# Metaformer layer on eight cores: batch statistics of the second image on ScalarE and VectorE's products, convolution input from a shifted copy of x

### Which function is being tuned?

```python
def _ln_c(v, eps=1e-6):                       # norm over the channels, per pixel
    m = jnp.mean(v, axis=1, keepdims=True)
    s = jnp.var(v, axis=1, keepdims=True)
    return (v - m) / jnp.sqrt(s + eps)

def _L0_conv_ref(x, W):                       # x (n, 128, 56, 56)
    t = x.reshape(n, 2, 64, 56, 56).sum(axis=1)
    t = t.reshape(n, 32, 2, 56, 56)
    tp = jnp.pad(t, ((0, 0), (1, 1), (0, 0), (0, 0), (0, 0)))
    w1 = jnp.stack([tp[:, i:i + 32] for i in range(3)], axis=1)
    w1 = jnp.roll(w1, SHIFT, axis=5)          # SHIFT = 1
    wp = jnp.pad(w1, ((0, 0), (0, 0), (0, 0), (0, 0), (0, 0), (1, 1)))
    w2 = jnp.stack([wp[..., l:l + 56] for l in range(3)], axis=5)
    out = jnp.einsum('nijmplo,jimlk->njpok', w2, W)
    t5 = out.transpose(0, 2, 3, 1, 4).reshape(n, 56, 56, 128)
    t5 = jnp.roll(t5, SHIFT, axis=1)
    return t5.transpose(0, 3, 1, 2)

def _L0_ffn_ref(x, W, V, gamma, beta):
    Wx = jnp.einsum('bti,hi->bth', x, W)
    flat = Wx.reshape(B * T, H)
    mean = jnp.mean(flat, axis=0)             # over all images and pixels
    var = jnp.var(flat, axis=0)
    Wx = ((flat - mean) * jax.lax.rsqrt(var + BN_EPS) * gamma + beta).reshape(B, T, H)
    def step(yt, wx_t):
        yt = jax.nn.sigmoid(wx_t + yt @ V.T)
        return (yt, yt)
    _, ys = jax.lax.scan(step, y0, jnp.swapaxes(Wx, 0, 1))
    return jnp.swapaxes(ys, 0, 1)

x = x + _L0_conv_ref(_ln_c(x), L0_conv_W)
t = _to_tokens(x)                             # (128, 3136, 128)
t = t + _L0_ffn_ref(_ln_t(t), L0_ffn_W, L0_ffn_V, L0_ffn_gamma, L0_ffn_beta)
x = _from_tokens(t, x)
```

### What was edited?

- The host also hands over a copy of x moved by one row and one column (cyclically), and the convolution's branch reads it. So the pieces need no row from before, the copy that wrapped a column on ScalarE and the copy of a row go, and the spread of the first norm is one product instead of two. The padded rows are 57 wide with one zero column shared between neighbouring rows, and every tap has 56 columns.
- The statistics of z of the first image of a pair are still taken by VectorE. Those of the second image are made of two sums: ScalarE squares its z in place at the end of its tick and accumulates the squares, and VectorE's second norm, now a three-operand instruction, accumulates its products over both images, whose mean goes through the projection once at the end.
- After the pipeline some more small steps join the two kinds of sums.

```diff
-PADW = W + 2
+ROWP = W + 1
+XHW = ROWS * ROWP + 2
...
 LAG_NORM = 13
-LAG_WRAP = 14
...
-        folded = carve(PLSLOTS * (H + 1) * W).rearrange("p (s r w) -> p s r w", s=PLSLOTS, w=W)
+        folded = carve(PLSLOTS * TOK).rearrange("p (s t) -> p s t", s=PLSLOTS)
...
-        zstat = carve(AGG * TPI * 2 * 6).rearrange("p (n k) -> p n k", k=6)
-        zturn = carve(TURNS * 3).rearrange("p (n k) -> p n k", k=3)
+        zstat = carve(AGG * TPI * 6).rearrange("p (n k) -> p n k", k=6)
+        zpart = carve(2 * 2 * AGG * TPI).rearrange("p (b k n) -> p b k n", b=2, k=2)
+        zturn = carve(2 * TURNS).rearrange("p (k n) -> p k n", k=2)
+        zfirst = carve(2 * TURNS).rearrange("p (n k) -> p n k", k=2)
...
-        xhl = carve(XHSLOTS * 2 * ROWS * PADW // 2).bitcast(F16).rearrange("p (k a r w) -> p k a r w", k=XHSLOTS, a=2, w=PADW)
-        XS1 = 4 * TN + (PLSLOTS * (H + 1) + PUSLOTS * H) * W + 2 * TOK
+        xhl = carve(XHSLOTS * 2 * XHW // 2).bitcast(F16).rearrange("p (k a n) -> p k a n", k=XHSLOTS, a=2)
...
+        def padded(t, a):
+            return xhl[:, t.n % XHSLOTS, a, 0:ROWS * ROWP].rearrange("p (r w) -> p r w", w=ROWP)[:, :, 1:ROWP]
         def low_at(t):
-            return FOLDED + (t.pair % PLSLOTS * (H + 1) + ROWS * t.g + 1) * W
+            return FOLDED + t.pair % PLSLOTS * TOK + TN * t.g
...
-                at_least(sp, s_xn, (p - PLSLOTS) * TPI + min(last + 1, TPI))
+                at_least(sp, s_xn, (p - PLSLOTS) * TPI + last)
...
-                                 pair_tokens(p)[i, 0:HALF, first * TN:last * TN]).then_inc(s_low[k][p % PLSLOTS], 16)
+                                 pair_tokens(rb, p)[i, 0:HALF, first * TN:last * TN]).then_inc(s_low[k][p % PLSLOTS], 16)
...
-                t = Step(j, LAG_WRAP)
-                if t.live:
-                    act.wait_ge(s_xl, t.n + 1)
-                    v = xhl[:, t.n % XHSLOTS]
-                    act.copy(v[:, :, :, 1:2], v[:, :, :, PADW - 1:PADW]).then_inc(s_wrap, 1)
...
-                    act.copy(xhl[:, t.n % XHSLOTS, 0, :, 2:PADW], normed(t)).then_inc(s_xh, 1)
+                    act.copy(padded(t, 0), normed(t)).then_inc(s_xh, 1)
...
-                t = Step(j, LAG_SUMS)
-                if t.live and t.g == TPI - 1:
-                    act.wait_ge(s_fold, t.n + 1)
-                    low = folded[:, t.pair % PLSLOTS]
-                    act.copy(low[:, 0:1, :], low[:, H:H + 1, :]).then_inc(s_wrapped_row, 1)
...
+                t = Step(j, LAG_STATS)
+                if t.live:
+                    turn, k = t.n // (AGG * TPI), t.n % (AGG * TPI)
+                    if k == 0:
+                        at_least(act, s_turn, turn - 1)
+                    act.wait_ge(s_z, 2 * (t.n + 1))
+                    ins = act.activation(zbank[1][:, 0:TN], zbank[1][:, 0:TN], ACT.Square,
+                                         accum_out=zpart[:, turn % 2, 1, k:k + 1])
+                    ins.then_inc(s_zsq, 1)
...
-                dve.wait_ge(s_fold, (t.pair + 1) * TPI)
-                dve.wait_ge(s_wrapped_row, t.pair + 1)
-                dve.tensor_tensor(normed(t), folded[:, t.pair % PLSLOTS, ROWS * t.g:ROWS * (t.g + 1), :],
-                                  normed(t), ALU.mult).then_inc(s_xn, 1)
+                dve.wait_ge(s_fold, t.n + 1)
+                dve.tensor_tensor(rbank[:, 0:TN], folded[:, t.pair % PLSLOTS, TN * t.g:TN * (t.g + 1)],
+                                  rbank[:, 0:TN], ALU.mult).then_inc(s_xn, 1)
...
-                dve.tensor_tensor(xhl[:, t.n % XHSLOTS, 1, :, 2:PADW], normed(t),
-                                  xhl[:, t.n % XHSLOTS, 0, :, 2:PADW], ALU.subtract).then_inc(s_xl, 1)
+                dve.tensor_tensor(padded(t, 1), normed(t), padded(t, 0), ALU.subtract).then_inc(s_xl, 1)
...
+                turn, at = t.n // (AGG * TPI), t.n % (AGG * TPI)
+                if at == 0:
+                    at_least(dve, s_turn, turn - 1)
                 v = xs[:, t.pair % XSLOTS, :, TN * t.g:TN * (t.g + 1)]
-                dve.tensor_tensor(v, v, ubank[:, :, 0:TN], ALU.mult).then_inc(s_u, 1)
+                ins = dve.scalar_tensor_tensor(v, v, 1.0, ubank[:, :, 0:TN], ALU.mult, ALU.mult,
+                                               accum_out=zpart[:, turn % 2, 0, at:at + 1])
+                ins.then_inc(s_u, 1)
             def batch_stats(t):
                 at = t.n % (AGG * TPI)
                 if at == 0:
                     at_least(dve, s_agg, t.n // (AGG * TPI))
-                for i in range(2):
-                    dve.wait_ge(s_z, 2 * t.n + i + 1)
-                    dve.bn_stats(zstat[:, 2 * at + i, :], zbank[i][:, 0:TN]).then_inc(s_bn, 1)
-            def join_stats(t):
+                dve.wait_ge(s_z, 2 * t.n + 1)
+                dve.bn_stats(zstat[:, at, :], zbank[0][:, 0:TN]).then_inc(s_bn, 1)
+            def join_first(t):
                 if t.n % (AGG * TPI) == AGG * TPI - 1:
                     turn = t.n // (AGG * TPI)
-                    dve.wait_ge(s_bn, 2 * t.n + 2)
-                    dve.bn_aggr(zturn[:, turn, 1:3], zstat[:, :, :].rearrange("p n k -> p (n k)")).then_inc(s_agg, 1)
+                    dve.wait_ge(s_bn, t.n + 1)
+                    dve.bn_aggr(zfirst[:, turn, :], zstat[:, :, :].rearrange("p n k -> p (n k)")).then_inc(s_agg, 1)
+            def join_sums(turn):
+                dve.wait_ge(s_zsq, (turn + 1) * AGG * TPI)
+                dve.wait_ge(s_u, (turn + 1) * AGG * TPI)
+                dve.tensor_reduce(zturn[:, :, turn:turn + 1], zpart[:, turn % 2], mybir.AxisListType.X, ALU.add).then_inc(s_turn, 1)
...
+                    join_first(tz)
+                    if tz.n % (AGG * TPI) == 1 and tz.n > 1:
+                        join_sums(tz.n // (AGG * TPI) - 1)
...
+            join_sums(TURNS - 1)
             dve.wait_ge(s_agg, TURNS)
-            step(dve.bn_aggr(zmv[:, :], zturn[:, :, :].rearrange("p n k -> p (n k)")))
-            step(dve.tensor_scalar(v(0), zmv[:, 1:2], EPS_BN, None, ALU.add))
+            dve.wait_ge(s_turn, TURNS)
+            squared = zstat[:, 0:6, :].rearrange("p n k -> p (n k)")[:, 0:TURNS]
+            step(dve.tensor_reduce(zsum[:, :], zturn[:, :, :], mybir.AxisListType.X, ALU.add))
+            step(dve.tensor_scalar(zsum[:, :], zsum[:, :], 1.0 / (B * TOK), None, ALU.mult))
+            dve.sem_inc(s_bnok, 1)
+            step(dve.tensor_tensor(squared, zfirst[:, :, 0], zfirst[:, :, 0], ALU.mult))
+            step(dve.tensor_tensor(squared, squared, zfirst[:, :, 1], ALU.add))
+            step(dve.tensor_reduce(v(8), squared, mybir.AxisListType.X, ALU.add))
+            step(dve.tensor_scalar(v(8), v(8), 0.5 / TURNS, zsum[:, 1:2], ALU.mult, ALU.add))
+            dve.wait_ge(s_zmean, 1)
+            step(dve.tensor_copy(zmv[:, 0:1], banks[5][:, 0:1]))
+            step(dve.tensor_tensor(zmv[:, 1:2], zmv[:, 0:1], zmv[:, 0:1], ALU.mult))
+            step(dve.tensor_tensor(zmv[:, 1:2], v(8), zmv[:, 1:2], ALU.subtract))
+            step(dve.tensor_scalar(v(0), zmv[:, 1:2], 0.0, EPS_BN, ALU.max, ALU.add))
...
-                rows = rstd[(t.pair + 1) % 2]
-                pe.matmul(rbank[:, 0:W], pick_pair[:, (t.g - 1) % TPI, :], rows[:, TN - W:TN], start=True, stop=True)
-                pe.matmul(rbank[:, W:TN], pick_pair[:, t.g, :], rows[:, 0:TN - W], start=True, stop=True).then_inc(s_rb, 1)
+                pe.matmul(rbank[:, 0:TN], pick_pair[:, t.g, :], rstd[(t.pair + 1) % 2][:, :],
+                          start=True, stop=True).then_inc(s_rb, 1)
...
-                    width = W - 1 if tap == 2 else W
                     half = slice(HALF * i, HALF * (i + 1))
-                    dst = cbank[:, i, 0:TN].rearrange("p (r w) -> p r w", w=W)[:, :, 0:width]
-                    return pe.matmul(dst, w[half, tap, :], xhl[half, t.n % XHSLOTS, a, :, tap:tap + width], start=first, stop=last)
-                pe.wait_ge(s_wrap, t.n + 1)
+                    rows = xhl[half, t.n % XHSLOTS, a, tap:tap + ROWS * ROWP].rearrange("p (r w) -> p r w", w=ROWP)[:, :, 0:W]
+                    return pe.matmul(cbank[:, i, 0:TN], w[half, tap, :], rows, start=first, stop=last)
+                pe.wait_ge(s_xl, t.n + 1)
...
-                at_least(pe, s_bn, 2 * (t.n - 1) + i + 1)
+                at_least(pe, s_zsq if i else s_bn, t.n)
...
+            pe.wait_ge(s_bnok, 1)
+            pe.matmul(banks[5][:, 0:1], wc_t[:, :], zsum[:, 0:1], start=True, stop=True).then_inc(s_zmean, 1)
...
+    rolled = [np.ascontiguousarray(np.roll(b, (1, 1), (2, 3))) for b in blocks]
...
+    rb = [given(f"r{c}", rolled[c]) for c in range(CORES)]
...
```

More of the change, by code:

```diff
@@ L122, in norm_round, with metaformer_layer @@
     return (n if 0 < n <= ROUNDS else None), at
-def metaformer_layer(nc, xb, conv_w, ffn_w, ffn_v, gamma, beta, out):
+def metaformer_layer(nc, xb, rb, conv_w, ffn_w, ffn_v, gamma, beta, out):
     x1_dram = nc.dram_tensor("x1_dram", (OWN, C, TOK), F32).ap()
@@ L132, in metaformer_layer, with pair_tokens @@
```

(54 more changed lines are left out.)

3 lines of the change are left out of this document (1 added, 2 removed).

### Where does the old version spend its time?

The page is one execution under the profiler, slowest core; times in us unless marked ns, Lnnn a source line. Parts: engine busy times, 40 slices in busy tenths (PEclk is TensorE's granted clock), DMA queues, the critical chain, the costliest instruction groups (busy, mean ns, idle before and its releaser), DMA issues. The chain is left out here.

```text
span 2628.8 us, 50563 instructions; the slowest of 8 cores (2623.9 to 2628.8 us)
## 1 busy us (share of the span) xinstructions
PE 2447.6 (93%) x18284; PEld 1027.9 (39%) x18284; DVE 2363.7 (90%) x3494; ACT 1926.6 (73%) x3416; POOL 2132.1 (81%) x1217
## 2 busy tenths in 40 slices
PE   4899989999999999999999999999999999799996
PEld 1333333333333333333333333333333333276664
DVE  4688889999999999999999999999999999889995
ACT  3666667777777777777777777777777776477774
POOL 5677879999999999999999999999999996644444
PEclk8999999999999999999999999999999999999998
DMA  8989898777777777777778878777777772445522
GB/s 203 267 232 248 225 250 198 188 191 193 192 191 191 193 191 191 191 190 190 188 193 197 197 197 196 194 194 191 187 190 191 192 187 91 161 134 197 197 99 99
DMA packets 82094, 498.62 MB, mean 190 GB/s; under 512 B 9848, under 2 KB 18092, under 8 KB 67756
## 3 DMA queue, kind: packets, MB, share of 16 engines
q1 hardware_dynamic: 81844, 495.31, 72.4%
HBM read 437.27 MB, written 51.69 MB: 186 GB/s over the span
## 5 line engine op out<-in xcount | busy, mean ns | idle before, releaser
L355 POOL TENSOR_TENSOR arena<-arena 128x896 f32<-128x896 f32 x440 | 920.2, 2091 | 254.5 <-ACT arena L612 254.1
L537 POOL TENSOR_TENSOR arena<-arena 128x896 f16<-128x896 f32 x448 | 857.6, 1915 | 28.0 <-ACT arena L630 23.1
L952 PE MATMUL banks<-arena,cw_all 64*128 64x448 f16 x7056 | 745.8, 353 | 40.7 <-DVE arena L771 34.9
L589 ACT ACTIVATE arena<-arena 128x896 f32<-128x896 f32 x448 | 426.0, 951 | 410.0 <-DVE arena L771 410.0
L771 DVE TENSOR_TENSOR arena<-arena,banks 128x896 f32<-128x896 f32 x448 | 480.9, 1074 | 60.1 <-PE banks L952 43.7
L967 PE MATMUL banks<-arena,wc_h 128*128 128x448 f16 x1792 | 487.4, 354 | 35.7 <-POOL arena L537 31.6
L788 DVE BATCH_NORM_STATS2 arena<-banks 128x6 f32<-128x448 f32 x896 | 516.2, 617 | 3.8 <-PE banks L967 3.7
L952 PEld LDWEIGHTS banks<-arena,cw_all 64*128 64x128 f16 x7056 | 320.8, 94 | 446.1 <-issue 143.8
L779 DVE TENSOR_TENSOR arena<-arena,banks 128x896 f32<-128x896 f32 x448 | 483.5, 1079 | 2.6 <-PE banks L939 0.5
L984 PE MATMUL banks<-arena,sel_pair 128*32 128x448 f32 x896 | 429.7, 562 | 35.2 <-DVE arena L355 17.9
L612 ACT ACTIVATE arena<-arena 128x896 f32<-128x896 f32 x448 | 425.3, 950 | 32.8 <-DMA arena<-x 24.8
(11 more groups left out here) (129 smaller groups left out, 2789.5 us busy)
## 6 DMA issues: line engine op xcount, KB each, us to landing
arena<-x SPq DMA_DIRECT2D x64, 1792.0 KB, 10.9
arena<-x SPq DMA_DIRECT2D x124, 784.0 KB, 18.9
arena<-x SPq DMA_DIRECT2D x64, 1344.0 KB, 15.6
arena<-x SPq DMA_DIRECT2D x132, 448.0 KB, 12.9
arena<-x SPq DMA_DIRECT2D x124, 336.0 KB, 16.0
x_dram<-arena SPq DMA_DIRECT2D x8, 3136.0 KB, 22.3
arena<-x_dram SPq DMA_DIRECT2D x4, 6272.0 KB, 22.8
out_x<-arena SPq DMA_DIRECT2D x4, 6272.0 KB, 20.1
```

Source lines behind the costliest of these rows:

```text
L355: eng.tensor_tensor(low, low, two_steps(k + TN, up_at(t)), ALU.add).then_inc(s_fold, 1)
L537: pool.tensor_tensor(ul[:, t.n % 3], xs[:, t.pair % XSLOTS, :, TN * t.g:TN * (t.g + 1)], uh[:, t.n % 3], ALU.subtract).then_inc(s_ul, 1)
L589: act.activation(x1sq[:, t.n % 2], xs[:, t.pair % XSLOTS, :, TN * t.g:TN * (t.g + 1)], ACT.Square).then_inc(s_sq1, 1)
L952: return pe.matmul(dst, w[half, tap, :], xhl[half, t.n % XHSLOTS, a, :, tap:tap + width], start=first, stop=last)
```

### How long did it take before?

| | |
|---|---|
| time, median of 3 | 2632.01 us (2630.47 to 2633.37) |
| the profiled execution's own time | 2630.67 us |
| its span (slowest core) | 2628.8 us |
| busy PE / DVE / POOL / ACT | 93% / 90% / 81% / 73% |
| granted TensorE clock, mean of a core | 0.984 to 0.988 |
| DMA, mean | 190 GB/s |

### What was predicted before the run?

The prediction took the pipeline's tick rate to bound the kernel, with VectorE falling behind TensorE's rhythm. From 2632 us it took 76 us (448 ticks at 0.17 us) and added 3 us for the join: 2559 us, range 2515 to 2610.

### Did it help?

Slower: a run takes 0.87% more time than it did.

Executions in which one die was over 1% slower than the other at a lower clock are left out of the means and ratios. The nine executions of the changed kernel that are left took 2654.6 us on average (2642.2 to 2673.3), the nine of the kernel before 2631.7 us (2630.4 to 2633.4); the ratio is 1.0087, 95% interval [1.0066, 1.0108], so it is slower by about 23 us, which is clear of the noise though under 1%. (The medians of all twelve executions of each are 2660.51 and 2632.01 us.) The profiled execution of the changed kernel took 2660.67 us, that of the kernel before 2630.67 us. In five of the nine executions of the changed kernel, this one among them, two or more cores ran longer at a lower mean granted TensorE clock (0.965 to 0.977, the others 0.98 or more); these five took 2660.2 to 2673.3 us, the other four 2642.2 to 2646.3 us.

The account below looks back on a forecast made before the run.

Parts of the forecast that it names:

- The pipeline's rate decides, and TensorE's own rhythm of 4.52 us a tick does not move: All but the last 340 us: one pipeline of ticks sets the time; TensorE's floor of 4.52 us a tick hardly moves.
- The 0.29 us a tick above that rhythm: Middle 1,000 us: ticks take 4.81 us against TensorE's 4.52; the difference is lost where VectorE falls behind.
- 4.4 us a tick: GpSimd in the pipeline: keeps its work, has 79.4 us of wait left, so allows about 4.4 us a tick.
- VectorE has up to 0.53 us less in a tick: VectorE, each tick: one of two 617 ns statistics goes, an 84 ns accumulator read comes; at most 0.53 us less.
- ScalarE has 0.3 to 0.5 us more: ScalarE, each tick: loses a 257 ns copy, gains a square of about 0.5 us and an accumulator read.
- ScalarE runs later in the ticks with norm steps: Ticks with norm steps: ScalarE running later is why only about 0.17 of the 0.29 us is expected back.
- 448 ticks give back 0.17 us each: Whole pipeline: about 0.17 us less in each of 448 ticks, 76 us in all.
- The longer join costs 3 us: Before the recurrence: the longer join of the statistics adds some 3 us.
- The other side, 0.05 us a tick and 2657 us: ScalarE's end-of-tick square delays VectorE's cast and GpSimd's next squares, 0.05 us a tick net: 2657 us; slower given 0.09.

### Why was the prediction wrong?

The forecast was 2559 us, 73 us faster; the kernel became slower by 23 us on average, 2654.6 against 2631.7 us, and by 10 to 15 us in the four of nine executions in which no core ran at a lower clock.

**The main cause.** Most of the time is a pipeline of rounds of seven ticks, and a round is set by a ring: GpSimd's two large instructions of each tick and its norm steps, which run without a gap for most of the round, then TensorE, the norm's first steps, and one stretch in which GpSimd waits 2 us for VectorE's addition and ScalarE behind it. The change touched the ring in two places. The half microsecond taken off VectorE was lost ahead of the addition, at a step with maximum and epsilon that reads and writes SBUF and ended 0.25 us after GpSimd's instruction in both kernels, however early it began (0.49 or 0.72 us long before, 1.12 us after). ScalarE's new square, in the one tick of seven that also holds the norm's logarithm and exponential, let GpSimd wait 0.36 us more. Both are shown by runs. With the square left out in that tick alone, the round fell from 33.95 to 33.56 us and the kernel took 2621.88 us; left out in another tick, nothing changed (33.96 us, 2645.47 us). With the squares and the sums undone but the moved copy kept, VectorE had its second statistic back and the round was 33.60 us, against the 33.56 us with one statistic and no square in that tick, so the statistic cost at most 0.05 us a round. With the step folded into another instruction of VectorE in 44 rounds, these fell to 32.98 us. The change's 0.28 us a round is the 0.36 us less about 0.07 us that the moved copy gains, and 14.5 us in 52 rounds.

**The second part, not settled.** In five of nine executions two or more cores ran at a lower granted clock; in the profiled one it was the stage of the core's own images, 0.83 between 100 and 300 us on cores 6 and 7 (between the levels of 1.2 and 2.4 GHz; 0.81 throughout from 140 to 280 us), where all cores of the kernel before had 0.97. The first eleven rounds of core 7 took 14.0 us more than before, those of core 0 3.6 us more, which is no more than executions differ: with the third tap over 55 columns core 0 took 407.9 us for them, under the 408.5 us of before. On core 7 TensorE was busy 189.8 of the 200 us, before 184.0 us. With the sums alone on the kernel before two cores also showed 0.84, so the moved copy is not needed for it. Nor are the sums: with the moved copy alone, in one of two executions four cores were about 20 us longer than the rest at a mean clock of 0.973 to 0.976. It did not come in any of five executions with the third tap over 55 columns, nor in any of 25 of the kernel before. What brings the clock down stays open.

Point by point:

- *The pipeline's rate decides, and TensorE's own rhythm of 4.52 us a tick does not move.* Right: 4.53 us after.
- *The 0.29 us a tick above that rhythm are lost because VectorE falls behind, so less work on it gives time back.* This is the step that failed. VectorE was the busiest after TensorE, with short waits at its addition and others waiting for it at many places, and the prediction took this for the limit in every tick. What the rows showed in its place: GpSimd busy 914 of 1,000 us, and nearly all of its waiting (79.4 us) in one group, behind ScalarE. A round of 33.95 us is 30.8 us of GpSimd's work and 3.2 us of its idle time; before, it was 30.8 us and 2.9 us. The prediction had this engine's average, 4.4 us a tick, and took it for a limit that was not reached. With the step that waits for GpSimd folded into another one, the round fell to 32.98 us; with that and a second statistic put into the same tick, it was 0.65 us longer. So VectorE's time counts in one tick of seven, and only if it is not hidden by this wait.
- *VectorE has up to 0.53 us less in a tick.* Right as a bound (busy time per tick 4.54 us before, 4.12 us after, 0.42 us less), worth nothing. Its waits for the convolution and for ScalarE's cast grew from 40.8 to 128.7 us in the millisecond, which takes up 88 of the 93 us saved.
- *ScalarE has 0.3 to 0.5 us more, on an engine with 0.87 us of wait a tick.* The size was right (square and read hold the engine for 0.55 us, a copy of 0.26 us is gone; busy 777.6 of 1,000 us before, 841.3 us after, 0.34 us more a tick). The average slack misled: there is up to about 2 us of it in some ticks and none in the tick of the norm's exponential, where the square stood ahead of two steps that GpSimd waits for. The prediction did say that ScalarE runs later in the ticks with norm steps, but only as a deduction from a gain that was not there.
- *448 ticks give back 0.17 us each.* They lost 0.04 us each.
- *The longer join costs 3 us.* From VectorE's last aggregate of statistics to the cast of the matrix for the second part it took 4.7 us before and 5.9 us after, 1.2 us more; in the whole it does not show (from the start of the last addition to the end 378.4 us before, 377.8 us after).
- *The other side, 0.05 us a tick and 2657 us, by ScalarE's square that delays GpSimd.* In size nearly what came (0.04 us a tick), and given 0.09. That the whole came so near, 2654.6 us, is partly luck, since it takes in the executions with cores at a lower clock. The way was through the norm's steps to GpSimd and not through the cast of each tick: leaving out the square in a tick without norm steps, which would have shown a share of the cast, changed nothing (33.96 us a round).

The Trainium skill, in the page Advanced Engine Details and Errata, section "VectorE Performance Modes", says that GpSimd instructions and VectorE's two-port instructions block each other. The trace agrees: the step, 0.43 us long where no GpSimd instruction was under way, took 1.12 us in each steady round of the changed kernel, and GpSimd's instruction beside its end took 2.04 us, against 1.90 us with the step folded away.

### What carries over to other kernels?

In a pipeline of several engines, draw the ring first: find the engine that works without a gap, see in which tick it waits and for whom, and ask of a saving whether it lies in that stretch and whether a step behind it (here one that has to wait for another engine's instruction) will swallow it. Averages of slack over ticks tell little where one tick in seven carries extra steps: work is moved to an engine cheaply only in the ticks in which it waits. A short instruction that meets another engine's long one can be worth more to remove than a large instruction.

### What did the hardware show unexpectedly?

- A VectorE step over 64 x 448 float32 elements in SBUF, one input, took 0.43, 0.49, 0.60, 0.72, 1.12 or 1.25 us in steady rounds of the four kernels and ended 0.23 to 0.29 us after GpSimd's instruction each time; folded away in 44 rounds it gave back 0.97 us a round, 0.14 us of it on GpSimd's own next instruction.
- The read of an accumulator is an instruction of its own. On ScalarE the records are 528 ns for the square and 184 ns for the read, and the next instruction starts 0.55 us after the square does. On VectorE the read is a record of 79 ns, but the next instruction starts together with it, and the product of three operands takes as long (1,078 ns) as that of two (1,079 ns).
- The granted clock of two cores was 0.81 from 140 to 280 us, while the two other cores of the same die had 0.98. Cores at a lower clock than the others of their die came in some executions of the changed kernel, of the moved copy alone and of the sums alone.
